# Chunk 0's scores behind the first projection, and block 0's first compares in ScalarE's opening

**Profiler page.** The page is one execution under the profiler, slowest core; times in us unless marked ns, Lnnn a source line. Parts: engine busy times, 40 slices in busy tenths (PEclk is TensorE's granted clock), DMA queues, the critical chain, the costliest instruction groups (busy, mean ns, idle before and its releaser), DMA issues.

```text
span 714.6 us, 17165 instructions
## 1 busy us (share of the span) xinstructions
PE 669.9 (94%) x7127; PEld 552.0 (77%) x7127; DVE 531.8 (74%) x889; ACT 523.5 (73%) x744; POOL 220.1 (31%) x237
## 2 busy tenths in 40 slices
PE   4547999999999999999999999999999999999995
PEld 4447998998999999999999999999984444444443
DVE  2999989999998999899899899989877011111104
ACT  2799999999989989999998999999632232222232
POOL 4014523557547419408434141440511000000000
PEclk9968999999999999999999999999999999999999
DMA  8979999419609706903940110000015022444001
GB/s 177 100 154 210 106 194 145 46 49 195 70 2 230 80 4 194 108 12 122 144 47 18 44 17 1 2 10 23 2 48 218 16 69 108 147 148 142 6 16 30
DMA packets 47464, 61.70 MB, mean 86 GB/s; under 512 B 22944, under 2 KB 40992, under 8 KB 44960
## 3 DMA queue, kind: packets, MB, share of 16 engines
q0 software_dynamic: 18432, 16.79, 25.2%
q1 hardware_dynamic: 28768, 43.73, 19.9%
q10 hardware_dynamic: 192, 0.13, 0.1%
HBM read 94.11 MB, written 16.84 MB: 155 GB/s over the span
## 4 chain that ended last, share of the span: by engine, by line
PE 76%; ACT 20%; issue 1%; DVE 1%; DMA 1%; SPq 0%; DVEq 0%; ACTq 0%
PE ps L638 26%; PE ps L648 24%; ACT ring L787 17%; PE ps L683 16%; PE ps L665 5%; PE ps L673 2%; PE ps L576 1%; ACT parts L794 1%; DMA xs<-in_x_dram 1%; PE ps L554 1%; ACT parts L821 0%; PE ps L593 0%; PE ps L719 0%; PE ps L725 0%; ACT s_all L783 0%
## 5 line engine op out<-in xcount | busy, mean ns | idle before, releaser
L787 ACT ACTIVATE ring<-s_all,dbig 128x512 fp8e4<-128x512 f32 x589 | 431.2, 857 | 24.3 <-PE ps L638 24.3
L638 PE MATMUL ps<-parts,ring 128*128 128x132 f16 x4096 | 415.2, 223 | 24.8 <-DVE ring L1160 22.5
L648 PE MATMUL ps<-parts,maskT 128*128 128x260 f16 (+1 forms) x2048 | 387.2, 270 | 0.0
L638 PEld LDWEIGHTS ps<-parts,ring 128*128 128x128 fp8e4 x4096 | 323.9, 98 | 50.9 <-issue 25.7
L1178 DVE TENSOR_SCALAR ring<-s_all,dneg 128x512 uint8<-128x512 f32 x435 | 227.3, 619 | 14.3 <-PE ps L638 14.2
L648 PEld LDWEIGHTS ps<-parts,maskT 128*128 128x128 fp8e4 x2048 | 162.4, 98 | 0.0
L1160 DVE TENSOR_TENSOR ring<-ring,maskT 128x2048 int32<-128x2048 int32 x64 | 149.7, 2341 | 3.2 <-ACT ring L787 3.2
L492 POOL DMA_DIRECT2D mask<-in_adj_dram x128 | 79.7, 638 | 65.1 <-DMA mask<-in_L_gnn_x_dram 24.0
L1289 DVE TENSOR_TENSOR sums<-ps,xs 128x512 f32<-128x512 f32 x7 | 4.8, 692 | 119.5 <-PE ps L673 119.5
L683 PE MATMUL ps<-maskT,mask 128*128 128x512 fp8e4 x384 | 90.0, 387 | 0.0
L683 PEld LDWEIGHTS ps<-maskT,mask 128*128 128x128 f16 x384 | 36.8, 96 | 52.9 <-issue 8.0
(11 more groups left out here) (133 smaller groups left out, 365.4 us busy)
## 6 DMA issues: line engine op xcount, KB each, us to landing
mask<-in_adj_dram POOLq DMA_DIRECT2D x128, 128.0 KB, 13.7
mask_words<-maskT SPq DMA_DIRECT2D x6, 2048.0 KB, 7.4
maskT<-mask_words SPq DMA_DIRECT2D x4, 2048.0 KB, 8.5
s_all<-s_rows SPq DMA_DIRECT2D x7, 1024.0 KB, 9.3
ring<-mask_words SPq DMA_DIRECT2D x2, 2048.0 KB, 10.6
xs<-in_x_dram SPq DMA_DIRECT2D x8, 256.0 KB, 6.8
mask<-in_L_gnn_x_dram SPq DMA_DIRECT2D x4, 512.0 KB, 7.9
x_sums<-x_turned_sums SPq DMA_DIRECT2D x128, 16.0 KB, 3.3
```

The lines of the kernel that those rows point to most:

```text
L638: mm = pe.matmul(ps[:, bank, at:at + HB], ringf8[:, c % RING, h, cols, k], head_parts[:, c * K + k, h], start=(c == 0 and k == 0 and (h == ...
L648: mm = pe.matmul(ps[:, 2 * t + 1, HB:HB + width], maskTf8[:, par, c, cols, k], z_x2_part[:, c * K + k, r, 0:width], start=False, stop=done ...
L787: return act.activation(ringf8[:, c % RING, h, :, k], s_all[:, par, h, :], ACT.Relu, bias=dbig[:, c * K + k, h:h + 1], scale=STEP_GAIN, sa ...
```

**Old kernel.**

| what | value |
|---|---|
| time, median of 3 | 716.24 us |
| time of the profiled execution / its span | 716.45 / 714.6 us |
| busy PE, DVE, ACT, POOL | 669.9, 531.8, 523.5, 220.1 us |
| TensorE clock granted, 59 to 64 us, with the 5.0 us wait | 0.92 |
| TensorE clock granted, 64 to 70 us | 0.50 |
| TensorE clock granted, 70 to 115 us | 1.00 |
| longest waits of PE from 20 us on | 17.5 and 5.0 us, for DVE's line 1160 |

**Reference program.**

```python
def _L0_gnn_ref(h, adj, W, a):
    hp = (h @ W).reshape(n, H, FH)
    a_src, a_dst = (a[:, :FH], a[:, FH:])
    s = jnp.einsum('nhf,hf->hn', hp, a_src)
    d = jnp.einsum('nhf,hf->hn', hp, a_dst)
    e = jax.nn.leaky_relu(s[:, :, None] + d[:, None, :], ALPHA)
    e = jnp.where(adj[None, :, :] > 0, e, -jnp.inf)
    attn = jax.nn.softmax(e, axis=2)
    out = jnp.einsum('hij,jhf->ihf', attn, hp).reshape(n, H * FH)
    return jax.nn.elu(out)

def _cxin_conv(x, a, eps, W, b):
    ax = a @ x
    h = ax + (1.0 + eps[0]) * ax
    for i in range(L):
        h = jax.nn.relu(h @ W[i].T + b[i])
    return h

x = _layernorm(x + _L0_gnn_ref(x, adj, L0_gnn_W, L0_gnn_a), axis=-1)
# _L1_gnn_ref: _cxin_conv of x and of x2 over adj, concatenated, @ Wm.T + bm
x = _layernorm(x + _L1_gnn_ref(x, L1_gnn_x2, adj, adj, ...), axis=-1)
```

**Patch.** TensorE's four score products of chunk 0 move from behind the last projection to behind the first, each with its own signal, and ScalarE copies them out one by one. VectorE scales chunk 0's d at once, the rest as before. ScalarE makes six compares between the copies of the opening and two after the exponentials. `ACT_FIRST` is new, and the parts stand at other chunks in the lists of ScalarE and VectorE.

```diff
--- before.py
+++ after.py
@@ -43,7 +43,7 @@
 PARTS = 3
 GROUP = 8
 ACT_STEPS = 9
-ACT_FIRST = (12, 10, 11, 11, 11, 11, 9, 10)
+ACT_FIRST = (15, 11, 12, 12, 12, 10, 9, 10)
 X2_FROM = 4
 SLOPE = 0.2
 LN_EPS = 1e-5
@@ -193,6 +193,7 @@
         xw_sums = sem("xw_sums")
         xw_ready = sem("xw_ready")
         ds_ready = sem("ds_ready")
+        dbig_first = sem("dbig_first")
         dbig_ready = sem("dbig_ready")
         top_ready = sem("top_ready")
         wt_turned = sem("wt_turned")
@@ -281,7 +282,7 @@
         def s_there(n, par):
 
             if isinstance(n, int) and n == 0:
-                return s_first, 1
+                return s_first, H
             return s_landed[par], (n + par) * 8
 
         def gin_chunks(eng, step):
@@ -496,7 +497,7 @@
             load_chunk(0)
             pool.wait_ge(top_ready, 1)
             pool.partition_all_reduce(topall[:], top[:], P, RMAX).then_inc(topall_ready, 1)
-            pool.wait_ge(s_first_sums, 1)
+            pool.wait_ge(xw_sums, NC)
             pool.wait_ge(x2_landed, 16 * NB)
             load_chunk(1)
             pool.wait_ge(x2_top, 1)
@@ -550,6 +551,7 @@
                             pe.wait_ge(xt_even, g // 2 - 1)
                         else:
                             pe.wait_ge(xt_odd, g // 2 - 1)
+                        pe.wait_ge(s_first, g - NC // 2 + 1)
                     for k in range(K):
                         last = pe.transpose(ps[:, g % (NC // 2), k * P:(k + 1) * P], xs[:, g * K + k, :], ident[:])
                     last.then_inc(xt_turned, 1)
@@ -582,16 +584,20 @@
             pe.wait_ge(x_landed[0], 16 * NB)
             turn_x(range(NC // 2))
             pe.wait_ge(w_src_ready, 1)
-            project(range(2))
+            project(range(1))
+            for h in range(H):
+
+                if h % 2 == 0:
+                    pe.wait_ge(xt_even, h // 2 + 1)
+                else:
+                    pe.wait_ge(xt_odd, h // 2 + 1)
+                pe.matmul(ps[:, h, :], w_src_all[:, h, :], xT[:, 0:CH], start=True,
+                          stop=True).then_inc(s_first_sums, 1)
+            project(range(1, 2))
             pe.wait_ge(x_landed[1], 16 * NB)
             turn_x(range(NC // 2, NC))
             project(range(2, NC))
 
-            pe.wait_ge(xw_ready, 6)
-            pe.wait_ge(ds_ready, 6)
-            for h in range(H):
-                last = pe.matmul(ps[:, h, :], w_src_all[:, h, :], xT[:, 0:CH], start=True, stop=True)
-            last.then_inc(s_first_sums, 1)
             pe.wait_ge(wt_landed, 16 * (2 * L + 1))
             pe.wait_ge(xw_ready, 7)
             pe.wait_ge(ds_ready, 7)
@@ -601,7 +607,7 @@
             pe.wait_ge(xw_ready, NC)
             pe.wait_ge(ds_ready, NC)
             pe.transpose(ps[:, 6, 0:P], s_cols[:], ident[:]).then_inc(s_turned, 1)
-            pe.wait_ge(s_first, 1)
+            pe.wait_ge(s_first, H)
             pe.wait_ge(wt_ready, 1)
             pe.wait_ge(s_row_ready, 1)
 
@@ -771,21 +777,41 @@
                     ps[:, bank:bank + 2, :].rearrange("p b (k n) -> p (b k) n", k=2)[:, :, 0:F],
                     ACT.Copy).then_inc(xw_ready, 1)
 
+            def greater(n, par, c, k, h):
+
+                return act.activation(ringf8[:, c % RING, h, :, k], s_all[:, par, h, :], ACT.Relu,
+                                      bias=dbig[:, c * K + k, h:h + 1], scale=STEP_GAIN, saturate=False)
+
+            def first_compares(a, b):
+                for k, h in steps[a:b]:
+                    last = greater(0, 0, 0, k, h)
+                return last
+
+            def first_scores():
+
+                for h in range(H):
+                    act.wait_ge(s_first_sums, h + 1)
+                    act.activation(s_all[:, 0, h, :], ps[:, h, :], ACT.Copy).then_inc(s_first, 1)
+
             turned_x(0)
             turned_x(2)
             projected(0)
+            first_scores()
             projected(1)
             turned_x(4)
             turned_x(6)
-            for g in range(2, NC):
-                projected(g)
-            act.wait_ge(s_first_sums, 1)
-            act.activation(s_all[:, 0, :, :], ps[:, 0:H, :], ACT.Copy).then_inc(s_first, 1)
-
-            def greater(n, par, c, k, h):
-
-                return act.activation(ringf8[:, c % RING, h, :, k], s_all[:, par, h, :], ACT.Relu,
-                                      bias=dbig[:, c * K + k, h:h + 1], scale=STEP_GAIN, saturate=False)
+            act.wait_ge(s_first, H)
+            act.wait_ge(dbig_first, 1)
+            first_compares(0, 1)
+            projected(2)
+            projected(3)
+            first_compares(1, 2)
+            projected(4)
+            projected(5)
+            first_compares(2, 3)
+            projected(6)
+            projected(7)
+            first_compares(3, 6)
 
             def first_parts(j):
 
@@ -803,18 +829,16 @@
                 act.wait_ge(wt_turned, 1)
                 act.activation(wt[:].rearrange("p l n -> p (l n)"),
                                ps[:, 4:6, :].rearrange("p b n -> p (b n)"), ACT.Copy).then_inc(wt_ready, 1)
-                act.wait_ge(dbig_ready, 1)
-                act.wait_ge(s_first, 1)
-                for k, h in steps[0:2]:
-                    greater(0, 0, 0, k, h)
+                first_compares(6, 8)
                 for j in range(2):
                     first_parts(j)
-                for k, h in steps[2:act_count(0, 0)]:
-                    last = greater(0, 0, 0, k, h)
-                last.then_inc(act_steps, 1)
+                first_compares(8, act_count(0, 0)).then_inc(act_steps, 1)
+                act.wait_ge(dbig_ready, 1)
                 for c in range(1, NC):
                     if c == 2:
-                        for j in (2, 3, 4):
+                        first_parts(2)
+                    if c == 3:
+                        for j in (3, 4):
                             first_parts(j)
                     if c == 4:
                         act.wait_ge(x2_scale, 1)
@@ -1008,6 +1032,8 @@
             turned_x(1)
             turned_x(3)
             projected(0)
+            dve.wait_ge(ds_ready, 1)
+            dve.tensor_scalar(dbig[:, 0:K], d_cols[:, 0:K], STEP_GAIN, None, ALU.mult).then_inc(dbig_first, 1)
             projected(1)
             turned_x(5)
             turned_x(7)
@@ -1016,7 +1042,7 @@
 
             dve.wait_ge(ds_ready, NC)
             dve.wait_ge(xw_top, NC)
-            dve.tensor_scalar(dbig[:], d_cols[:], STEP_GAIN, None, ALU.mult).then_inc(dbig_ready, 1)
+            dve.tensor_scalar(dbig[:, K:NT], d_cols[:, K:NT], STEP_GAIN, None, ALU.mult).then_inc(dbig_ready, 1)
             dve.tensor_reduce(top[:, H:H + 1], top_xw[:], X, ALU.max)
             dve.tensor_reduce(top[:, 0:H], d_cols[:].rearrange("p t h -> p h t"), X,
                               ALU.max).then_inc(top_ready, 1)
@@ -1101,15 +1127,16 @@
                 if c == 2:
                     second_parts(2)
                     x2_maximum()
+                if c == 3:
+                    second_parts(3)
                     product(5)
-                    second_parts(3)
-                if c == 3:
                     second_parts(4)
                     x2_scales()
+                    product(6)
                 if c == 4:
-                    product(6)
+                    product(7)
                     x2_rest()
-                    product(7)
+                if c == 5:
                     second_parts(5)
                 if c == 6:
                     second_parts(6)
```

**After the run.** The edit cost 1.5% of the run time.

The changed kernel takes 727.62 us, the median of 4 runs (724.54 to 729.04), against 716.33 us before (715.34 to 717.04). The ratio is 1.0154 with a 95% interval of 1.0139 to 1.017: slower by 11.3 us. The profiled execution of the changed kernel took 729.04 us, its span is 727.0 us, 12.4 more than before.

What follows compares the result with a forecast made beforehand. From 85 us on TensorE, nearly always busy, was taken as the bound; before that ScalarE carries the chain of waits and VectorE hands it work. Sum: 716.2 + 9.1 + 2.5 - 2.3 = 725.5 us, range 720.5 to 729.

Steps and rivals of the forecast that it cites:

- The part behind the mask: Block 0, chunk 4: group 5's second part, now behind the mask, releases the catch-up at 87.2 us, not 78.14; TensorE 9.1 late.
- The late opening: Opening of block 0: exponentials 2.3 us later, first operand parts some 3.3 later, ScalarE leaving chunk 3 about 3.5 late.
- strongest rival: Opening to catch-up: exponentials not delayed, ScalarE at chunk 4's end near 77, catch-up near 80.7, 714 us; faster given 0.05.
- When TensorE ends chunk 3: Block 0, before the catch-up: TensorE done with chunk 3 near 78.5 us, then idle until the part's release.
- The lower clock in the catch-up: Catch-up in block 0, after TensorE's wait: the lower clock makes it cost about 2.5 us more.
- What comes back later: After the catch-up: TensorE's waits for ScalarE's evacuation are given back, 2.3 us off the sum.
- The rival that the compares on ScalarE are to blame: Chunks 0 to 4, experiments' theory: ScalarE's list is late; old compare counts would give 720 to 723 us; no chance given.

**Why the prediction was right, and which step missed.**

**The main cause.** The changed kernel is slower because VectorE makes the second half of group 5's operand part after chunk 4's mask instead of before it. TensorE needs that part for the catch-up, which has to come ahead of its own chunk 4, so it stood still for 6.77 us and then ran part of the catch-up at half clock. With this one line put back the kernel took 719.67 us instead of 727.62; with this one line moved in the kernel before, it took 721.71 instead of 716.21. The forecast was 725.5 us, in a range of 720.5 to 729. The other 3.5 us over the kernel before are not shared out: the new opening alone costs 2.0, and the rest of the moved parts and the new compare counts were not tried singly.

**The part behind the mask: right.** The prediction followed VectorE's list and put ScalarE's end of chunk 4 at 83.7 us, the mask 2.2 and the subtraction 1.2 us behind it, and so the release of the catch-up at 87.2. Measured: mask from 83.72, part from 85.94 to 87.19, catch-up from 87.24. That the times agree so closely is luck in part: in that execution x landed 0.6 us later than in the one that the prediction was worked out from.

**The late opening: right.** Exponentials 2.3 us later, first parts some 3.3, ScalarE 3.5 us late behind chunk 3 were forecast. Measured: exponentials at 31.83 instead of 29.02 us, parts at 35.34 instead of 31.74, and ScalarE's x2 step behind chunk 3 at 70.41 instead of 66.75; each figure holds 0.6 us of a later landing of x in that execution. What the late opening delays runs through VectorE: moved alone, with the counts and part places of before, the opening made the kernel 718.20 us, 2.0 more than before. Chunk 0's mask started 2.8 us later there, with no idle time of VectorE ahead of it, so six compares that ScalarE had made early did not help there. The prediction's strongest rival, a faster kernel at 714 us, needed exponentials that are not delayed, and they were.

**When TensorE ends chunk 3: off, without effect.** It was put near 78.5 us and was 80.47, so the wait was 6.77 us instead of 8.7. The release time alone sets the delay, and that was right: 9.1 us forecast, 9.10 in the traces, of which 0.6 is the later landing of x.

**The lower clock in the catch-up: right, somewhat too large.** 2.5 us were forecast; the catch-up took 9.17 us instead of 7.31, so 1.9. In the changed kernel's trace the granted clock is 0.50, that is 1.2 of 2.4 GHz, from 87.2 to 91.0 us, after TensorE had stood idle from 80.47 to 87.24, and 0.98 from 91.0 to 96.2 us, while it was busy. The Trainium skill, in "TensorE: Matmul & The Clock Gate", Part 1, "What's actually happening", says that the throttled state is the default and that activity releases it. By that rule a wait can cost more than its own length, and this trace agrees, with 1.9 us on top of 6.8; a wait of 1.82 us at chunk 2 of the same trace cost nothing more.

**What comes back later: missed.** The prediction took off 2.3 us, since TensorE's waits for ScalarE's evacuation would go under in the delay. They did, but more came up anew. In block 1 TensorE waited 2.61 us for the mask of chunk 1 and lost another 1.3 us at a granted clock of 0.51. These 3.9 us, for which the sum had no term, less the 0.6 by which the clock term was too large, are why 725.5 us was too low; the traced execution, at 729.04 us, also lies 1.4 above the median of 727.62.

**How that wait came about.** VectorE makes that mask behind the evacuation of block 0 and seven compares of chunk 2. Block 0 ended 11 us later than before, but GpSimd's adds began only 3.3 us later (127.84 instead of 124.51), and so they fell on these compares, which took 5.50 us instead of 2.87. In six kernels the two go together: where the adds began after the mask, the compares took 2.86 to 2.88 us and TensorE did not wait for it (the kernel before, the new opening alone, the changed kernel with the line put back); where they met, the compares took 4.07, 5.50 and 6.78 us and TensorE waited 0.71, 2.61 and 3.96 us (the kernel before with only the line moved, the changed kernel, the changed kernel with the old compare counts). Before the change the adds fell on the next compares but one, which took 7.21 us (at 126.37), and TensorE did not wait for them. The Trainium skill, in "SBUF — State Buffer", "Who interferes with whom", says that VectorE and GpSimd share a port pair, and that with VectorE in a two-port mode, which `tensor_scalar` (the operation of these compares) can enter where its operands allow it, whoever issues first holds the pair for the whole instruction while the other is blocked. The traces are in keeping with that in time and direction; no run here shows the mode of these compares, and none took GpSimd's work away, so that the adds slowed them is argued and not shown.

**The rival that the compares on ScalarE are to blame: wrong.** With the compare counts of before put into the changed kernel, seven compares less on ScalarE in chunks 0 to 4, it took 729.13 us, no less than 727.62. TensorE still waited 6.80 us for the part behind the mask.

**What to carry to other kernels.**

When work moves down in an engine's list, read what now stands ahead of it there, and what those things wait for: a 1.25 us subtraction, put behind a mask that waits for a third engine, held the bottleneck engine for 6.8 us. Price such a wait on TensorE with the slow stretch behind it. Before pulling work forward on an engine, see whether that engine holds what comes next: ScalarE's six early compares did nothing for chunk 0, whose mask was held by VectorE's own list. A delay does not simply absorb later waits either: follow each engine's list past the late point. An engine that is delayed less, as GpSimd was here, then works beside other steps than before.

**What the runs showed of the hardware that was not expected.**

A short wait brought the lower clock as well, and not at once: in the changed kernel TensorE waited 3.06 us until 73.05 us, made its first steps at full pace, and then fell to half. Timeline of TensorE there:

```profile
73.05 0.40 PE L644 MATMUL ps<-parts,ring 128*128 128x132 f16 x4 [3.06 <-DVE ring L1187]
...
73.76 0.40 PE L644 MATMUL ps<-parts,ring 128*128 128x132 f16 x4
...
74.11 0.65 PE L644 MATMUL ps<-parts,ring 128*128 128x132 f16 x4
```

The same four matmuls take 0.40 us up to 73.76 and 0.65 us from 74.11 on; the granted clock from 73 to 76 us is 0.68. With group 5's second part put back ahead of chunk 4's mask, TensorE waited the same 3.06 us there, until 71.33 us, and the slow rows came almost at once (0.54 us, then 0.65). Waits of 1.82 us (changed kernel) and 2.27 us (line put back) at chunk 2 of block 0 were followed by rows of 0.40 us, while the 2.61 us wait in block 1 of the changed kernel was followed by a granted clock of 0.51. So the same length of wait was followed by the lower clock sooner in one execution and later in the other.
